# Local attention: the mask of two score banks added by two 64-row products instead of two 128-row products

### Which function is being tuned?

```python
def local_attention(q, k, v):
    w = n // WINDOW                                  # WINDOW = 64
    bq = q.reshape(b, h, w, WINDOW, d) * QK_SCALE
    bk, bv = look_around(bk), look_around(bv)        # block before, own block
    sim = jnp.einsum('bhwid,bhwjd->bhwij', bq, bk)
    mask = (i < j) | (i > j + WINDOW) | (j == -1)
    sim = jnp.where(mask, -jnp.finfo(sim.dtype).max, sim)
    attn = jax.nn.softmax(sim, axis=-1)
    return jnp.einsum('bhwij,bhwjd->bhwid', attn, bv)
```

### What was edited?

Both masks used to be products over all 128 rows of the array. Now, for every tile but the first of a batch, bank 5 is written by a product of the rows 0 to 63 and bank 6 by one of the rows 64 to 127. The mask repeats itself from row 64 on (in the first tile of a batch it doesn't, and this tile keeps the old form), so each half takes two identities of 64 side by side as weights: 64 x 128, from a new tile `ident_w`, which VectorE fills once with two copies.

```diff
+        ident_w = fsb("ident_w", [P, 2, WIN], BF16)
...
+            for w in range(2):
+                half = slice(WIN * w, WIN * w + WIN)
+                dve.tensor_copy(ident_w[half, :, :], ident[half, half][:, None, :].to_broadcast([WIN, 2, WIN]))\
+                    .then_inc(narrowed, 1)
...
             if l == 0 and t == 0:
-                pe.wait_ge(narrowed, 3)
+                pe.wait_ge(narrowed, 5)
             c0 = t % TB * P
             for n in range(2):
-                pe.matmul(banks(5 + n).rearrange("p (h c) -> p h c", c=P), ident_b[:, :],
-                          mask_b[:, min(t % TB, 1), :][:, None, :].to_broadcast([P, FH // 2, P]),
-                          start=True, stop=True)
+                if t % TB == 0:
+                    one, seen = ident_b[:, :], mask_b[:, 0, :]
+                else:
+                    half = slice(WIN * n, WIN * n + WIN)
+                    one, seen = ident_w[half].rearrange("p w c -> p (w c)"), mask_b[half, 1, :]
+                pe.matmul(banks(5 + n).rearrange("p (h c) -> p h c", c=P), one,
+                          seen[:, None, :].to_broadcast([seen.shape[0], FH // 2, P]), start=True, stop=True)
```

More of the change, by code:

```diff
@@ L1051, in adaln_block @@
             att_sems, attention = local_attention(l, psum, sb, new_sem, dict(before), XF, XA, XS, ident, minus_half,
-                                                  fw_qkv, fw_o, xpos[:, l], mask, mask_b, ident_b, ident_r)
+                                                  fw_qkv, fw_o, xpos[:, l], mask, mask_b, ident_b, ident_w, ident_r)
             before.update(att_sems)
@@ L1088, in local_attention @@
 def local_attention(l, psum, sb, new_sem, before, XF, XA, XS, ident, minus_half, fw_qkv, fw_o, xpos, mask, mask_b,
-                    ident_b, ident_r):
+                    ident_b, ident_w, ident_r):
     def banks(a, n=1):
```

### Where does the old version spend its time?

How to read it: one execution, slowest core, us unless ns; L and a number is a source line. 1 busy time by engine, 2 the same in 40 slices (tenths; PEclk the granted TensorE clock), 3 DMA queues, 4 the chain that set the end, 5 groups by cost and what they waited for, 6 DMA issues and landing times. The chain is left out here.

```text
span 1158.6 us, 23134 instructions
## 1 busy us (share of the span) xinstructions
PE 1078.5 (93%) x8352; PEld 662.9 (57%) x8352; DVE 900.7 (78%) x1584; ACT 637.3 (55%) x1000; POOL 721.6 (62%) x526
## 2 busy tenths in 40 slices
PE   6784799999999999999999999779999898999988
PEld 4552445555554555455455546637777695777678
DVE  6995768777877788777887765669988589888867
ACT  3442365666566566666656654046666455666554
POOL 3662266667666666766666675699986337666526
PEclk9996799999999999999999999979999999999999
DMA  8899421524315143252333200201111100111111
GB/s 257 280 276 343 91 65 38 119 51 105 69 44 120 38 91 75 65 114 44 79 79 74 47 12 20 92 9 31 33 37 37 26 2 19 32 32 33 33 26 36
DMA packets 83457, 89.03 MB, mean 77 GB/s; under 512 B 32740, under 2 KB 66064, under 8 KB 83344
## 3 DMA queue, kind: packets, MB, share of 16 engines
q1 hardware_dynamic: 83344, 87.55, 29.9%
HBM read 53.57 MB, written 24.25 MB: 67 GB/s over the span
## 5 line engine op out<-in xcount | busy, mean ns | idle before, releaser
L825 DVE CUSTOM_DVE_ANT_0 junk<-psum,alibi 128x1024 bf16<-128x1024 f32 x256 | 312.6, 1221 | 135.2 <-PE psum L892 126.3
L797 ACT ACTIVATE E<-psum,keybias_sb 128x1024 f32<-128x1024 f32 x256 | 275.0, 1113 | 178.9 <-PE psum L916 165.6
L734 POOL TENSOR_TENSOR xpos_sb<-xpos_sb,E 128x1024 f32<-128x1024 f32 x96 | 231.3, 2410 | 127.8 <-ACT E L797 123.3
L928 PE MATMUL psum<-E,V 128*64 128x512 f32 x1024 | 247.9, 605 | 0.0
L892 PE MATMUL psum<-KH,QH 64*128 64x512 f32 x512 | 121.2, 469 | 15.8 <-DVE M L825 8.2
L928 PEld LDWEIGHTS psum<-E,V 128*64 128x64 f32 x1024 | 62.1, 136 | 117.7 <-issue 111.3
L738 POOL TENSOR_TENSOR xpos_sb<-xpos_sb 128x1024 f32<-128x1024 f32 x32 | 76.0, 2376 | 68.9 <-DVE xpos_sb L835 68.9
L892 PEld LDWEIGHTS psum<-KH,QH 64*128 64x128 f32 x512 | 49.7, 190 | 109.8 <-DVE M L825 93.3
L916 PE MATMUL psum<-QH,KH 64*128 64x512 f32 x512 | 102.4, 396 | 0.7 <-DVE M L825 0.7
L916 PE MATMUL psum<-QL,KH 64*128 64x512 f32 x512 | 101.5, 392 | 0.0
L916 PE MATMUL psum<-QH,KL 64*128 64x512 f32 x512 | 101.4, 392 | 0.0
(11 more groups left out here) (145 smaller groups left out, 2088.9 us busy)
## 6 DMA issues: line engine op xcount, KB each, us to landing
QH<-qa_scratch SPq DMA_DIRECT2D x64, 256.0 KB, 4.7
qa_scratch<-tH SPq DMA_DIRECT2D x8, 1024.0 KB, 5.6
qa_scratch<-tL SPq DMA_DIRECT2D x8, 1024.0 KB, 7.9
QL<-qa_scratch SPq DMA_DIRECT2D x64, 128.0 KB, 4.8
XF<-inverse_scratch SPq DMA_DIRECT2D x32, 256.0 KB, 3.5
vp_att<-v_att SPq DMA_DIRECT2D x64, 128.0 KB, 2.3
KH<-k_scratch SPq DMA_DIRECT2D x16, 256.0 KB, 4.0
KL<-k_scratch SPq DMA_DIRECT2D x16, 256.0 KB, 5.3
```

The lines of the kernel that those rows point to most:

```text
L734: pool.tensor_tensor(sum_p[:, s, :], first, E[:, k % 4, :], ALU.add)\
L797: act.activation(E[:, k % 4, :], scores(k % 2), ACT.Exp, bias=kb).then_inc(exp_done, 1)
L825: dve.tensor_tensor_reduce(junk[:, :], banks(max_bank(i, k), 2), alibi[:, s, :], -1.0, BIG, ALU.add, ALU.min, M[:, s, k:k + 1]).then_inc(m ...
L928: last = pe.matmul(banks(6 + i % 2)[HD * ch:HD * ch + HD, :], V[:, g, k, :], E[:, k % 4, ch * 512:(ch + 1) * 512], start=(k == 0), stop=(k ...
```

### How long did it take before?

| what | value |
|---|---|
| time, median of 3 | 1161.92 us (1161.27 to 1162.92) |
| profiled execution: time, span | 1160.41 us, 1158.6 us |
| TensorE (PE) busy over the span | 1078.5 us, 93% |
| VectorE (DVE), GpSimd (POOL), ScalarE (ACT) | 900.7, 721.6, 637.3 us |
| the mask products, PE L1343 | 64, 379 ns each (median), from 772.6 to 1104.6 us |
| their weight loads, PEld L1343 | 64, 96 ns each (median) |

### What happened to the run time?

About level: a run takes 0.29% less time than it did.

| | before | after |
|---|---|---|
| time, median | 1161.97 us (1161.11 to 1163.04, 8 runs) | 1158.09 us (1157.61 to 1160.06, 8 runs) |
| ratio after / before | | 0.9971, 95% interval 0.9961 to 0.9982 |
| profiled execution: time, span | 1160.41 us, 1158.6 us | 1160.06 us, 1158.3 us |

The medians lie 3.9 us apart. The ratio of the runs, 0.9971, puts the gain at 0.29% or 3.4 us, and its interval at 2.1 to 4.5 us. The two spans hardly differ, and this needs care: the profiled execution of after is the slowest of its eight, and the profiled one of before, at 1160.41 us, is faster than all eight of its own.

A forecast was written before the change was run, and what follows sets the result against it. TensorE was taken to bound the middle of the two local attention layers: 28 steps x 0.18 = 5.0 us saved, less some 0.5 us for layer ends and copies, gives 1161.9 - 4.5 = 1157.4 us, range 1154.8 to 1160.8 us.

The forecast's parts named there:

- TensorE sets the pace: Middle of each local attention layer: TensorE is busy for all 40 us of a stretch and sets the pace.
- The halves overlap: Mask pair: two 64-row products writing separate banks run together, as first-attention pairs do at 0.23 us to the next pair.
- The pair holds 0.34 us: Mask pair behind a full-array transpose: priced as the first attention's first 64-row pair behind a 128-row product, 0.34 us.
- 0.18 us less in each step: Mask to first score product: 0.52 - 0.34 = 0.18 us less in each of 28 steps, 5.0 us together.
- The ends of the layers give nothing: Toward layer ends TensorE waits for others, so shorter masks only lengthen waits; some 0.5 us off for that and the copies.
- VectorE's slack holds: Local attention steps: VectorE's slack of about 1 us a step exceeds 0.18 us, so most of the gain arrives.
- The way to the other side: Mask pair doesn't overlap; an exposed weight load adds 0.1 us in 28 steps, 1164.7 us; slower by over 0.2%: chance 0.05.

### Why was the prediction right?

The change was forecast to save 4.5 us, at 1157.4 us within 1154.8 to 1160.8 us, and it saved 3.9 us by the medians, at 1158.09 us. The direction and its main cause were right; the terms of the sum were partly wrong, and their misses partly cancel. The main cause of the gain, shown by the runs: the two mask products of a tile now run at the same time in the two row halves of the array, so that the pair holds TensorE for 0.32 us in place of 0.53 us, in a stage that TensorE bounds. With both products put into the same half, and nothing else altered, the pair held it for 0.53 us again, and the kernel took 1163.71 us beside 1161.23 us of the kernel before.

- **TensorE sets the pace, right.** It was busy for all of the 40 us in the stretches in mid-layer, and there each 0.1 us saved from product to product shortened the step by as much: 9.09 us before, 8.99 us after, 9.20 us with both products in one half, 8.84 us with four 64 x 64 products.
- **The halves overlap, right.** The second product starts 2 to 5 ns behind the first. The Trainium skill, "TensorE: Matmul & The Clock Gate", "The mechanism", says that matmuls at different row positions run concurrently and that a pack spans about one matmul and some 4 ns more for each further tile. The trace agrees: one product lasts 387 ns and the pair 0.39 us.
- **The pair holds 0.34 us, right in number but not in reason.** The trace has 0.32 us. The forecast took 0.34 us from 64-row pairs of the first attention (f32, not bf16), and supposed that such a pair is longer because it stands behind a product of the whole array. Masks written by four 64 x 64 products stand behind the same transpose, and hold only 0.24 us. Their form is that of the scores behind them. So the 0.08 us more of the pair goes with the change of form behind it, and that the two numbers are so close is luck.
- **0.18 us less in each step, missed in size.** This was the term of the sum that was mis-sized. It counted only from the mask on, and put the product ahead of it at no change. The form of a product is the piece of the array that it uses, rows x columns. The array now changes its form twice between the transpose and the scores, 128 rows to 64 x 128 and then to 64 x 64, where it changed once. The new change ahead of the mask took 0.10 us of every middle step: 0.21 us from transpose to mask, after 0.10 us. The pair saved 0.21 us, so 0.10 to 0.11 us stayed, in 18 of the 28 steps. With the wait for ScalarE moved behind the masks the 0.20 us stayed, so it isn't that wait. With the masks in the form of the scores the second change of form was gone: 0.24 us from mask to scores in place of 0.32 us, and the kernel took 1154.58 us, 6.65 us less than the 1161.23 us of the kernel before beside it. "Changing tiling mode (not just tile) drains the TensorE", says the Trainium skill, "TensorEngine Tiling (Array Packing)", "Key Properties". The traces agree that a change of form has a price, 0.10 us here ahead of the mask and some 0.08 us behind it; they don't show whether a drain or the late weight load is what takes it.
- **The ends of the layers give nothing, wrong.** The last three steps of each layer kept 0.19 us each, more than the middle ones: TensorE already waited 0.08 us ahead of the mask there, and the change of form added only 0.02 us to that. The two added copies, for which the same 0.5 us was meant, show no cost either: from the first transpose to the first mask it is 19.05 us, before 19.27 us. It was the opening of the first layer where two masks gave nothing, because VectorE needs 9.03 us from one row maximum to the next there, before and after, and 9.05 us in three further kernels with other masks or waits.
- **VectorE's slack holds, right in mid-layer.** It had 4.4 to 5.6 us of 40 free, and even the 0.25 us a step of the kernel with four products arrived in full (9.09 to 8.84 us).
- **The way to the other side: near in size, wrong in mechanism.** Without overlap, it said, the second weight load waits for the first product to leave, each of 28 steps pays 0.1 us for that, and the kernel takes 1164.7 us. With both products in one half the kernel took 1163.71 us, but the two weight loads were over within 0.11 us, and the pair held 0.53 us, no more than before the change. The 0.10 us was paid ahead of the pair, by the same change of form, in the 18 middle steps.

Term by term, 28 x 0.18 = 5.04 us was too high by 18 x (0.18 - 0.105) = 1.35 us in mid-layer and by 0.36 us at the opening of the first layer, and too low by 0.12 us in the eight steps where a mask gave 0.19 or 0.21 us. That leads to the 3.45 us of the two traces. The 0.5 us taken off for the ends and the copies had nothing to stand for, and made up for part of the rest. The medians say 3.9 us and the ratio of the runs 3.4 us, which the interval of 2.1 to 4.5 us doesn't tell from it.

The price that was left out could be read before the change, in the first attention, where 64-row and 128-row products take turns. Rows of TensorE there, in the kernel before:

```profile
397.54 0.40 PE L916 MATMUL psum<-QM,one_rows 64*128 64x512 f32 x2
397.76 0.41 PE L892 MATMUL psum<-KH,QH 64*128 64x512 f32 x2
398.10 1.94 PE L928 MATMUL psum<-E,V 128*64 128x512 f32 x8
399.96 0.50 PE L892 MATMUL psum<-KH,QH 64*128 64x512 f32 x2
```

A 64-row pair ahead of a pair of its own form holds 397.76 - 397.54 = 0.22 us, and one ahead of 128-row products 398.10 - 397.76 = 0.34 us. Of the 128-row pairs the last started at 399.44 us and holds 0.52 us, where one amid its own form holds 0.43 us. It is the same through the whole first attention: 256 such pairs amid their own form hold 0.43 us, and 90 ahead of a 64-row pair 0.53 us (medians). So the product ahead of a change of form holds the array some 0.1 us longer, which is what the transpose ahead of the new masks then did.

### What carries over to other kernels?

Two products of 64 rows cost the time of one here, in different row halves and banks, but a change of the array's form between neighbours had a price at both ends of the pair: 0.10 us ahead and about 0.08 us behind, where TensorE had no other wait. Count the changes of form from the last product ahead to the first one behind, and give a small product the form of one of its neighbours: here the masks in the scores' own 64 x 64 form gained 6.65 us by the medians, and in a form that matched neither neighbour 3.9 us. The intervals (3.8 to 7.7 us, 2.1 to 4.5 us) still overlap, but the step in mid-layer is shorter too, 8.84 us against 8.99 us. Read such a gain from start to start over the whole neighbourhood in the steady state, since one profiled execution of before and after can differ by more than the gain for reasons elsewhere (here 1.5 us ahead of the stage and 1.5 us behind it).

### What did the runs show of the hardware that was not expected?

- A wait that isn't for another engine can carry that engine's name. The mask's weight load was put down to ScalarE's copy, yet with that wait moved away the load came at the same distance behind the transpose, 0.20 us. Where the engine named had finished well before (here 854.00 + 0.63 = 854.63 us, and the load came at 854.82 us), the cause may be something that the trace has no event for.
- Weight loads got no shorter with the tile. The mask's took 96 ns for 128 x 128, 92 ns for 64 x 128 and 103 ns for 64 x 64 (medians). The last row, of the kernel with four products:

```profile
L1355 PEld LDWEIGHTS psum<-mask_b,ident_w x112: 102/103/103, 780.4 to 1097.6; 64*64 64x64 bf16 x112
```

- Weight loads began together with their product where the form changed, and ahead of it where it stayed. Behind the full-array transpose the loads of the 64 x 128 masks and their products both start at 854.82 us, and those of the 64 x 64 masks at 852.62 us; the old 128 x 128 masks loaded 0.04 us ahead of their product (853.67 and 853.71 us). With the masks in the form of the scores, the scores' loads began 0.21 us ahead of their products, and the unchanged scores took 0.97 us in place of 1.03 us. Whether the late load is the price of the change or only goes with it, no run tells.
